# First product in four pieces behind zero matmuls, last stores from two queues: a Strassen encoder-decoder kernel

## The chip, the cores and the metric
The kernel runs on one core of one Trainium2 chip. Times are device microseconds. The time before is 2208.82 us, the median of 3 runs (2208.11 to 2210.19). The trace is of one further execution under the profiler, which took 2215.02 us. The engines are named TensorE (PE for its matmuls, PEld for its weight loads), VectorE (DVE), ScalarE (ACT), GpSimd (POOL) and SyncE (SP). SP, ACT and POOL start DMAs: SP's go to queue q1, ACT's to q10, POOL's to q0. All data and outputs lie in HBM.

## The reference
With 2048 rows, 2 layers of width 1024 and 4096 features, in fp32:

```python
f = jax.nn.relu(jnp.einsum('bld,ldf->bf', x, W_enc) + b_enc)
x_hat = jnp.einsum('bf,lfd->bld', f, W_dec) + b_dec
```

x is (2048, 2, 1024), W_enc (2, 1024, 4096), W_dec (2, 4096, 1024). These are two matrix products: 2048x2048 by 2048x4096, and 2048x4096 by 4096x2048.

## The kernel before
The work is cut into four passes: two for the encoder (halves of the features) and two for the decoder. Each pass is one product of 2048x2048 matrices, done by a Strassen-Winograd scheme on two levels: 7 outer products (1024x1024 blocks), each of 7 inner products of 512x512 blocks. That makes 28 outer and 196 inner products (`PRODUCTS`).

An inner product multiplies a block of the left side ("a") with one of the right side ("w"). A block is 128 partitions x 2048 fp32 (1 MB): `KT` = 4 slices of 128 along the contraction, each with `N` = 512 columns. To keep fp32 accuracy each operand is split: `hi` is the value rounded to fp32r, made by ACT (`make_hi`, lines 568 to 584); `lo` is what is left, made by DVE (`make_lo_a`, `make_lo_w`, lines 640 to 654). The product is w_hi x a_hi + w_hi x a_lo + w_lo x a_hi. This is done in two chunks (`c` = 0, 1) of half a block, `HALF` = 1024 columns, in a ring of 3 chunk buffers. PE waits for both splits of a chunk; then for each of 4 output tiles n it runs 2 slices x 3 terms (lines 764 to 766), 24 matmuls a chunk and 48 a product. Each matmul is 128x128 by 128x512. The accumulators of even and odd products lie in two sets of PSUM banks; ACT or DVE adds or copies each product to a quarter of an output block (`evacuate`).

The other operands of the inner products are sums of the four blocks of an outer operand. DVE makes them in place: on the left side `sum_a` (line 663 S3, line 670 S2, line 675 S1, line 677 S4), on the right `sum_w` (686, 691, 698 and one more). DVE works strictly in the order of steps. In each step it does lo_a of chunk 0, lo_w of chunk 0, lo_a of chunk 1, then `sum_a`, lo_w of chunk 1, `sum_w`, and the evacuation of the step before. So in step 1 the lo_w of chunk 1 stands behind both sums of `sum_a`, and the second of them (line 670) needs the block A22.

At the start, SP loads the first left block in two halves of columns (lines 413, 414), and then A12, W21, A21, W12, W22 and A22 whole (line 397), and then the blocks of the next outer product. ACT loads the first right block in two halves (lines 619, 620) and two biases. PE starts when the first half of both sides is loaded and split. ACT's first operation also loads its table. Later, SP keeps the operands of one outer product ahead; it waits for the splits that free a slot. POOL adds terms to operands in flight and stores with accumulation. Behind the first loads SP puts copies for pre-computed sums (x_sum, w_pre) on the same queue.

At the end, the last inner product's sum is added to two outputs that were read back into two free operand slots (`tail(0)` in a_raw, `tail(1)` in w_raw). DVE does that per 512 columns (line 744), eight operations, alternating between the two; SP stores each to x_hat as it is done (line 458), 256 KB each, and waits for all of them.

Of the kernel before, what the change touches and what calls it, by code (L numbers as in the profile page):

```python
# [6 lines left out]
P = 128  # L7
ROWS, LAYERS, WIDTH, F = 2048, 2, 1024, 4096
D = LAYERS * WIDTH
N = 512  # L10
KT = 4
COLS = KT * N
HALF = COLS // 2
NT = 4
PAIRS = NT // 2

A_SLOTS, W_SLOTS, RING = 6, 6, 3

# [217 lines left out]
def build(nc, xT, w_enc, b_enc, w_dec, b_dec, out):  # L236
# [10 lines left out]
    with ExitStack() as ctx:  # L247
# [10 lines left out]
        w_hi = sb("w_hi", [P, RING, HALF], f32r)  # L258
        w_lo = sb("w_lo", [P, RING, HALF], f32r)
        quarter = [sb(f"quarter{b}", [P, 4, NT * N]) for b in range(2)]  # L260
        b_enc_cols = sb("b_enc_cols", [P, F // P])
        b_dec_cols = sb("b_dec_cols", [P, D // P])
        ps = [ctx.enter_context(nc.psum_tensor(f"ps{i}", [P, 2 * N], f32)) for i in range(2 * PAIRS)]
# [8 lines left out]
        pre_copied = [{b: sem(f"pre_copied{side}_{b}") for b in AT} for side in range(2)]  # L272
        pre_added = [{b: sem(f"pre_added{side}_{b}") for b in AT} for side in range(2)]
        biases_loaded = sem("biases_loaded")
        first_half = [sem("a_first_half"), sem("w_first_half")]
        negated = sem("negated")
        a_summed = sem("a_summed")
        w_summed = sem("w_summed")
# [7 lines left out]
        finished = sem("finished")  # L286
        tail_loaded = [sem(f"tail_loaded{i}") for i in range(2)]
        tail_summed = sem("tail_summed")
        tail_stored = sem("tail_stored")

        def slot(side, u, b):
            return raw[side][:, SLOT[side][u][b], :]
# [87 lines left out]
        def tail(i):  # L380

            side, name = ((0, "spare"), (1, "spare0"))[i]
            return raw[side][:, SLOT[side][OUTERS - 1][name], :], outputs_of(OUTERS - 1)[i][2]

        block = ctx.enter_context(nc.Block())

        @block.sync
        def _(sp):
            def load(u, side, b):
                if u >= OUTERS:  # L390
                    return
                name, (term, _, _) = recipe(u, side)
                s = SLOT[side][u][b]
                wait_source(sp, u, side, term, b)
                if KEPT_BEFORE[side, u, b]:
                    sp.wait_ge(kept[side][s], KEPT_BEFORE[side, u, b])
                sp.dma_start(raw[side][:, s, :], source(u, side, term, b)).then_inc(loaded[side][s], 16)

            def store(u, how, b, c, s):
                if how == FINISH:  # L400
                    sp.wait_ge(finished, FINISHED[u, b, s])
                else:
                    wait_complete(sp, u, b, s)
                i, j = AT[s]
                to = spilled[u // len(OUTER), i, j, :, :] if how == SPILL else result(u, c, s)
                sp.dma_start(to, part(b, s)).then_inc(stored[b][s], 16)

            def copy_pre(p, side, b):
                to, terms = pre_terms(p, side, b)
                wait_source(sp, p * len(OUTER), side, terms[0], b)  # L410
                sp.dma_start(to, source(p * len(OUTER), side, terms[0], b)).then_inc(pre_copied[side][b], 16)

            sp.dma_start(a_raw[:, 0, :HALF], xT[0, 0, 0, 0, :, :HALF]).then_inc(first_half[0], 16)
            sp.dma_start(a_raw[:, 0, HALF:], xT[0, 0, 0, 0, :, HALF:]).then_inc(loaded[0][0], 16)
            for side, b in ((0, "12"), (1, "21"), (0, "21"), (1, "12"), (1, "22"), (0, "22")):
                load(0, side, b)
            for step in range(STEPS):
                u, pos = divmod(step, POSITIONS)
                v = u + 1
                if pos == 0:  # L420
                    if u >= 1 and v < OUTERS:
                        sp.wait_ge(a_split, chunks(u - 1, 6))
                        sp.wait_ge(w_split, chunks(u - 1, 6))
                    load(v, 0, "11")
                    load(v, 1, "11")
                    load(v, 1, "12")
                if pos == 3 and v < OUTERS:
# [12 lines left out]
                for job in OUTPUT_AT.get(step - 1, []):  # L440
                    if job[1] != ONTO:
                        store(*job)
                for p, side, b in PRE_AT.get(step, []):
                    copy_pre(p, side, b)
                if step == PRODUCTS - 5:
                    sp.wait_ge(a_split, chunks(OUTERS - 2, 6))
                    sp.wait_ge(w_split, chunks(OUTERS - 2, 6))
                    for i in range(2):
                        to, c = tail(i)
                        (o, b), (_, s) = {"22": (O5, 1 - main_buffer(OUTERS - 1)), "21": (O4, main_buffer(OUTERS - 1))}[c], LAST_BLOCK  # L450
                        wait_stored(sp, b, s, STORED[of_outer(OUTERS - 1, o), b, s])
                        sp.dma_start(to, result(OUTERS - 1, c, s)).then_inc(tail_loaded[i], 16)
            for n in range(NT):
                for i in range(2):
                    at, c = tail(i)
                    cols = slice(n * N, (n + 1) * N)
                    sp.wait_ge(tail_summed, 2 * n + i + 1)
                    sp.dma_start(result(OUTERS - 1, c, LAST_BLOCK[1])[:, cols], at[:, cols]).then_inc(tail_stored, 16)
            sp.wait_ge(tail_stored, 16 * NT * 2)
            for b in range(2):  # L460
                for s in SUBS:
                    wait_stored(sp, b, s, STORED[OUTERS - 1, b, s])
# [92 lines left out]
        def _(act):  # L555
# [12 lines left out]
            def make_hi(q, c):  # L568
                u, pos = divmod(q, POSITIONS)
                t = 2 * q + c  # L570
                r = t % RING
                cols = slice(c * HALF, (c + 1) * HALF)
                if t >= RING:
                    act.wait_ge(tiles_done, tile_done(t - RING, NT - 1))
                if q == 0 and c == 0:
                    act.wait_ge(first_half[0], 16)
                elif c == 0 or q == 0:
                    wait_operand_a(u, pos)
                act.activation(a_hi[:, r, :], slot(0, u, A_OF[pos])[:, cols], ACT.Copy).then_inc(a_hi_made, 1)  # L579
                if q == 0 and c == 0:  # L580
                    act.wait_ge(first_half[1], 16)
                elif c == 0 or q == 0:
                    wait_operand_w(u, pos)
                act.activation(w_hi[:, r, :], slot(1, u, W_OF[pos])[:, cols], ACT.Copy).then_inc(w_hi_made, 1)  # L584

            def evacuate(q):

# [28 lines left out]
                act.wait_ge(loaded[side][SLOT[side][u][b]], FIRST[side, u, b])  # L616
                act.activation(slot(side, u, b), slot(side, u, b), ACT.Copy, scale=-1.0).then_inc(negated, 1)  # L617

            act.dma_start(w_raw[:, 0, :HALF], w_enc[0, 0, 0, 0, 0, :, :HALF]).then_inc(first_half[1], 16)
            act.dma_start(w_raw[:, 0, HALF:], w_enc[0, 0, 0, 0, 0, :, HALF:]).then_inc(loaded[1][0], 16)  # L620
            act.dma_start(b_enc_cols[:, :], b_enc[:, :]).then_inc(biases_loaded, 16)
            act.dma_start(b_dec_cols[:, :], b_dec[:, :]).then_inc(biases_loaded, 16)
            for step in range(STEPS):
                if step < PRODUCTS:
                    make_hi(step, 0)
                negations(2 * step - 1)
                if step < PRODUCTS:
                    make_hi(step, 1)
                if step == 1:
                    act.wait_ge(biases_loaded, 32)  # L630
# [2 lines left out]
                for job in OUTPUT_AT.get(step, []):  # L633
                    if job[1] == FINISH:
                        finish(*job)
                negations(2 * step)

        @block.vector
        def _(dve):
# [8 lines left out]
            def make_lo_w(q, c):  # L648
                u, pos = divmod(q, POSITIONS)
                t = 2 * q + c  # L650
                r = t % RING
                cols = slice(c * HALF, (c + 1) * HALF)
                dve.wait_ge(w_hi_made, t + 1)
                dve.tensor_tensor(w_lo[:, r, :], slot(1, u, W_OF[pos])[:, cols], w_hi[:, r, :].bitcast(f32), ALU.subtract).then_inc(w_split, 1)  # L654

            def sum_a(u, pos):
                a11, a12, a21, a22 = (slot(0, u, b) for b in A_BLOCKS)
# [52 lines left out]
            def evacuate(q):  # L710
# [9 lines left out]
                for n in range(PAIRS):  # L720
                    cols = slice(2 * n * N, 2 * (n + 1) * N)
                    dve.wait_ge(tiles_done, tile_done(2 * q + 1, 2 * n + 1))
                    dve.tensor_tensor(part(to, s)[:, cols], ps[q % 2 * PAIRS + n][:, :], part(before, s)[:, cols], ALU.add).then_inc(dve_evacs, 1)  # L723

            for step in range(PRODUCTS + 1):
                if step < PRODUCTS:
                    u, pos = divmod(step, POSITIONS)
                    make_lo_a(step, 0)
                    make_lo_w(step, 0)
                    make_lo_a(step, 1)  # L730
                    sum_a(u, pos)
                    make_lo_w(step, 1)
# [12 lines left out]

        @block.tensor
        def _(pe):
            for q in range(PRODUCTS):
                pos = q % POSITIONS
                for c in range(2):  # L750
                    t = 2 * q + c
# [45 lines left out]
```

## Time and profile before

| what | us |
|---|---|
| median of 3 runs | 2208.82 (2208.11 to 2210.19) |
| profiled execution, own time | 2215.02 |
| its span, first to last instruction | 2213.2 |
| PE busy | 2148.8 (97%) |
| DVE busy | 1779.4 (80%) |
| ACT busy | 1140.4 (52%) |
| POOL busy | 171.2 (8%) |
| mean granted clock of TensorE | 0.988 of full |
| HBM traffic | 408.97 MB read, 188.74 MB written |

"Busy" is the time in which an engine had an instruction at work; matmuls are pipelined, so two that overlap count once. A start time is in us from the start of the span. In a timeline the number behind the start is the duration, and what stands in brackets is how long the engine had been idle before and what ended that. The clock column of a window is the share of the full 2.4 GHz that TensorE was granted; a DMA share is the mean busy share of the core's 16 DMA engines.

### The profile page before, as it was taken

To read this page: it belongs to the slowest core of one execution; us is meant where nothing else is said; L and a number is where in the kernel's file an instruction comes from. 1 tells how busy PE (TensorE), PEld (TensorE's weight loads), DVE (VectorE), ACT (ScalarE), POOL (GpSimd) and SP (SyncE) were. 2 spreads that over 40 slices of the span, in tenths; PEclk is the share of its full clock that TensorE was granted. 3 is DMA by queue.
4 is the path that set the end of the run, shared out by engine and by line. 5 is a ranking of instruction groups with operands and counts; after the bars stand their busy time and mean duration, and the time that the engine had idled before them with its cause. 6 is when DMAs were issued, how large, how long until landed. Compare 5 with 4: busy or idle time off the path is not lost.

```text
span 2213.2 us, 23172 instructions
## 1 busy us (share of the span) xinstructions
PE 2148.8 (97%) x9408; PEld 1775.9 (80%) x9408; DVE 1779.4 (80%) x1344; ACT 1140.4 (52%) x1123; POOL 171.2 (8%) x214
## 2 busy tenths in 40 slices
PE   7996999999999979999999999999999999999998
PEld 6885888888888868888888878888888877888886
DVE  7776889888778958988787788889777868888985
ACT  4563444565755535345575644556544444444542
POOL 0110000010100001000000101000000010000110
PEclk9998999999999989999999999999999999999999
DMA  9999656998998989688695998868876599688986
GB/s 338 306 308 280 193 155 194 296 296 280 282 322 256 313 267 252 196 252 270 190 293 171 320 336 239 269 199 252 258 216 183 144 313 284 160 220 223 241 207 147
DMA packets 73579, 548.90 MB, mean 248 GB/s; under 512 B 8769, under 2 KB 8769, under 8 KB 10305
## 3 DMA queue, kind: packets, MB, share of 16 engines
q0 software_dynamic: 30240, 220.21, 45.4%
q1 hardware_dynamic: 42656, 326.13, 37.5%
q8 instruction: 75, 1.23, 0.2%
q10 hardware_dynamic: 576, 1.07, 0.2%
q14 instruction: 32, 0.25, 0.0%
HBM read 408.97 MB, written 188.74 MB: 270 GB/s over the span
## 4 chain that ended last, share of the span: by engine, by line
PE 89%; DMA 6%; issue 2%; DVE 2%; ACT 0%; SPq 0%; DVEq 0%; POOLq 0%
PE ps L764 30%; PE ps L766 30%; PE ps L765 30%; DMA a_raw<-xT 1%; DMA a_raw<-x_sum 1%; DMA f_sum<-a_raw 1%; DMA x_sum<-a_raw 1%; DMA a_raw<-f_sum 1%; DMA a_raw<-f_raw 0%; DVE w_lo L654 0%; DVE a_raw L677 0%; DVE a_lo L646 0%; DVE w_raw L691 0%; DVE quarter L723 0%; ACT a_raw L617 0%
## 5 line engine op out<-in xcount | busy, mean ns | idle before, releaser
L764 PE MATMUL ps<-a_hi,w_hi 128*128 128x512 f32 x3136 | 1227.1, 391 | 54.3 <-issue 27.4
L765 PE MATMUL ps<-a_lo,w_hi 128*128 128x512 f32 x3136 | 1225.3, 391 | 0.0
L766 PE MATMUL ps<-a_hi,w_lo 128*128 128x512 f32 x3136 | 1225.0, 391 | 0.0
L579 ACT ACTIVATE a_hi<-a_raw 128x1024 fp32r<-128x1024 f32 x392 | 415.0, 1059 | 740.4 <-PE ps L766 721.1
L764 PEld LDWEIGHTS ps<-a_hi,w_hi 128*128 128x128 f32 x3136 | 592.3, 189 | 180.1 <-issue 57.2
L646 DVE TENSOR_TENSOR a_lo<-a_raw,a_hi 128x1024 fp32r<-128x1024 f32 x392 | 477.3, 1218 | 311.4 <-ACT a_hi L579 311.4
L766 PEld LDWEIGHTS ps<-a_hi,w_lo 128*128 128x128 f32 x3136 | 592.0, 189 | 123.7
L765 PEld LDWEIGHTS ps<-a_lo,w_hi 128*128 128x128 f32 x3136 | 592.5, 189 | 123.0
L654 DVE TENSOR_TENSOR w_lo<-w_raw,w_hi 128x1024 fp32r<-128x1024 f32 x392 | 477.0, 1217 | 34.4 <-ACT w_hi L584 34.4
L584 ACT ACTIVATE w_hi<-w_raw 128x1024 fp32r<-128x1024 f32 x392 | 410.4, 1047 | 181.7 <-DMA w_raw<-w_pre 52.7
L723 DVE TENSOR_TENSOR quarter<-ps,quarter 128x1024 f32<-128x1024 f32 x328 | 389.5, 1215 | 42.4 <-PE ps L766 42.4
L617 ACT ACTIVATE w_raw<-w_raw 128x2048 f32<-128x2048 f32 x64 | 121.9, 1904 | 21.3 <-DMA w_raw<-w_enc 8.9
L595 ACT ACTIVATE quarter<-ps 128x1024 f32<-128x1024 f32 x62 | 63.7, 1028 | 71.7 <-PE ps L766 71.6
L663 DVE TENSOR_TENSOR a_raw<-a_raw 128x2048 f32<-128x2048 f32 x28 | 64.0, 2284 | 26.9 <-DMA x_sum<-a_raw 19.7
L617 ACT ACTIVATE a_raw<-a_raw 128x2048 f32<-128x2048 f32 x36 | 68.5, 1904 | 28.8 <-DMA a_raw<-f_raw 20.0
L606 ACT ACTIVATE quarter<-quarter,b_enc_cols 128x512 f32<-128x512 f32 x128 | 81.5, 709 | 1.4 <-DMA quarter<-spilled 1.4
L686 DVE TENSOR_TENSOR w_raw<-w_raw 128x2048 f32<-128x2048 f32 x28 | 63.9, 2283 | 1.8 <-DMA w_raw<-w_enc 1.8
L698 DVE TENSOR_TENSOR w_raw<-w_raw 128x2048 f32<-128x2048 f32 x28 | 64.2, 2293 | 1.0
L670 DVE TENSOR_TENSOR a_raw<-a_raw 128x2048 f32<-128x2048 f32 x28 | 63.9, 2282 | 1.2 <-DMA a_raw<-xT 1.2
L691 DVE TENSOR_TENSOR w_raw<-w_raw 128x2048 f32<-128x2048 f32 x28 | 63.9, 2282 | 0.0
L677 DVE TENSOR_TENSOR a_raw<-a_raw 128x2048 f32<-128x2048 f32 x28 | 63.9, 2282 | 0.0
L675 DVE TENSOR_TENSOR a_raw<-a_raw 128x2048 f32<-128x2048 f32 x28 | 63.9, 2281 | 0.0
(26 smaller groups left out, 284.4 us busy)
## 6 DMA issues: line engine op xcount, KB each, us to landing
w_raw<-w_dec SPq DMA_DIRECT2D x48, 1024.0 KB, 13.1
w_raw<-w_enc SPq DMA_DIRECT2D x47, 1024.0 KB, 13.9
a_raw<-f_raw SPq DMA_DIRECT2D x40, 1024.0 KB, 8.5
f_raw<-quarter SPq DMA_DIRECT2D x32, 1024.0 KB, 14.1
a_raw<-xT SPq DMA_DIRECT2D x31, 1024.0 KB, 11.5
x_hat<-quarter POOLq DMA_DIRECT2D x30, 1024.0 KB, 14.9
a_raw<-x_sum SPq DMA_DIRECT2D x24, 1024.0 KB, 8.8
w_raw<-w_enc POOLq DMA_DIRECT2D x24, 1024.0 KB, 13.0
```

The lines of the kernel that those rows point to most:

```text
L579: act.activation(a_hi[:, r, :], slot(0, u, A_OF[pos])[:, cols], ACT.Copy).then_inc(a_hi_made, 1)
L584: act.activation(w_hi[:, r, :], slot(1, u, W_OF[pos])[:, cols], ACT.Copy).then_inc(w_hi_made, 1)
L606: act.activation(tile, tile, ACT.Relu, bias=b_enc_cols[:, at:at + 1]).then_inc(finished, 1)
L617: act.activation(slot(side, u, b), slot(side, u, b), ACT.Copy, scale=-1.0).then_inc(negated, 1)
L646: dve.tensor_tensor(a_lo[:, r, :], slot(0, u, A_OF[pos])[:, cols], a_hi[:, r, :].bitcast(f32), ALU.subtract).then_inc(a_split, 1)
L654: dve.tensor_tensor(w_lo[:, r, :], slot(1, u, W_OF[pos])[:, cols], w_hi[:, r, :].bitcast(f32), ALU.subtract).then_inc(w_split, 1)
L663: dve.tensor_tensor(a21, a11, a21, ALU.subtract).then_inc(a_summed, 1)
L698: dve.tensor_tensor(b11, b22, b11, ALU.subtract).then_inc(w_summed, 1)
L723: dve.tensor_tensor(part(to, s)[:, cols], ps[q % 2 * PAIRS + n][:, :], part(before, s)[:, cols], ALU.add).then_inc(dve_evacs, 1)
L764: pe.matmul(bank, w_hi[:, r, w], a_hi[:, r, x], start=start, stop=False, skip_group_check=True)
L765: pe.matmul(bank, w_hi[:, r, w], a_lo[:, r, x], start=False, stop=False, skip_group_check=True)
L766: last = pe.matmul(bank, w_lo[:, r, w], a_hi[:, r, x], start=False, stop=stop, skip_group_check=True)
```

## The change
Three things are done.

1. The first block of either side is loaded in four pieces of 512 columns (256 KB each) instead of two halves. For the first product alone ACT and DVE split piece by piece (`make_hi_first`, `make_lo_first`), and PE multiplies piece by piece: for each of the four slices it waits for the operands of each of the three terms, and does the 4 output tiles under each (`first_product`). Matmuls and terms are the same 48, in another order.
2. DVE clears a 128x512 tile, and PE multiplies it 20 times with itself into a bank of the second product ahead of the first product.
3. The last block's eight stores are split between SP (those of a_raw) and ACT (those of w_raw).

```diff
+WARM_UP = 20
+        def store_tail(eng, i):
+            at, c = tail(i)
+            for n in range(NT):
+                cols = slice(n * N, (n + 1) * N)
+                eng.wait_ge(tail_summed, 2 * n + i + 1)
+                eng.dma_start(result(OUTERS - 1, c, LAST_BLOCK[1])[:, cols], at[:, cols]).then_inc(tail_stored[i], 16)
...
-            sp.dma_start(a_raw[:, 0, :HALF], xT[0, 0, 0, 0, :, :HALF]).then_inc(first_half[0], 16)
-            sp.dma_start(a_raw[:, 0, HALF:], xT[0, 0, 0, 0, :, HALF:]).then_inc(loaded[0][0], 16)
+            for k in range(KT):
+                cols = slice(k * N, (k + 1) * N)
+                sp.dma_start(a_raw[:, 0, cols], xT[0, 0, 0, 0, :, cols]).then_inc(piece_loaded[0][k] if k < KT - 1 else loaded[0][0], 16)
...
-            for n in range(NT):
-                for i in range(2):
-                    at, c = tail(i)
-                    cols = slice(n * N, (n + 1) * N)
-                    sp.wait_ge(tail_summed, 2 * n + i + 1)
-                    sp.dma_start(result(OUTERS - 1, c, LAST_BLOCK[1])[:, cols], at[:, cols]).then_inc(tail_stored, 16)
-            sp.wait_ge(tail_stored, 16 * NT * 2)
+            store_tail(sp, 0)
+            for i in range(2):
+                sp.wait_ge(tail_stored[i], 16 * NT)
...
+            def make_hi_first(c):
+                for h in range(KT // 2):
+                    k = c * (KT // 2) + h
+                    at, cols = slice(h * N, (h + 1) * N), slice(k * N, (k + 1) * N)
+                    for side, hi, made in ((0, a_hi, a_hi_made), (1, w_hi, w_hi_made)):
+                        act.wait_ge(piece_loaded[side][k] if k < KT - 1 else loaded[side][0], 16)
+                        act.activation(hi[:, c, at], raw[side][:, 0, cols], ACT.Copy).then_inc(made if h else piece_hi[side], 1)
...
-            act.dma_start(w_raw[:, 0, :HALF], w_enc[0, 0, 0, 0, 0, :, :HALF]).then_inc(first_half[1], 16)
-            act.dma_start(w_raw[:, 0, HALF:], w_enc[0, 0, 0, 0, 0, :, HALF:]).then_inc(loaded[1][0], 16)
+            for k in range(KT):
+                cols = slice(k * N, (k + 1) * N)
+                act.dma_start(w_raw[:, 0, cols], w_enc[0, 0, 0, 0, 0, :, cols]).then_inc(piece_loaded[1][k] if k < KT - 1 else loaded[1][0], 16)
...
+            store_tail(act, 1)
...
+            def make_lo_first(c):
+                for h in range(KT // 2):
+                    k = c * (KT // 2) + h
+                    at, cols = slice(h * N, (h + 1) * N), slice(k * N, (k + 1) * N)
+                    for side, hi, lo, made, split in ((0, a_hi, a_lo, a_hi_made, a_split), (1, w_hi, w_lo, w_hi_made, w_split)):
+                        dve.wait_ge(made if h else piece_hi[side], c + 1)
+                        dve.tensor_tensor(lo[:, c, at], raw[side][:, 0, cols], hi[:, c, at].bitcast(f32), ALU.subtract).then_inc(split if h else piece_lo[side], 1)
...
+            dve.memset(warm[:, :].bitcast(f32), 0.0).then_inc(warm_ready, 1)
...
+            def first_product():
+                for k in range(KT):
+                    c, h = divmod(k, KT // 2)
+                    at = slice(h * N, (h + 1) * N)
+                    for term in range(3):
+                        if term == 0:
+                            for side, made in ((0, a_hi_made), (1, w_hi_made)):
+                                pe.wait_ge(made if h else piece_hi[side], c + 1)
+                        if term == 1:
+                            pe.wait_ge(a_split if h else piece_lo[0], c + 1)
+                        if term == 2:
+                            pe.wait_ge(w_split if h else piece_lo[1], c + 1)
+                        for n in range(NT):
+                            bank = ps[n // 2][:, n % 2 * N:(n % 2 + 1) * N]
+                            w = slice(h * N + n * P, h * N + (n + 1) * P)
+                            a, b = ((a_hi, w_hi), (a_lo, w_hi), (a_hi, w_lo))[term]
+                            last = pe.matmul(bank, b[:, c, w], a[:, c, at], start=k == 0 and term == 0,
+                                             stop=k == KT - 1 and term == 2, skip_group_check=True)
+                            if h and term == 2:
+                                last.then_inc(tiles_done, 1)
+
+            pe.wait_ge(warm_ready, 1)
+            for _ in range(WARM_UP):
+                pe.matmul(ps[PAIRS][:, :N], warm[:, :P], warm[:, :], start=True, stop=True, skip_group_check=True)
+            first_product()
+            for q in range(1, PRODUCTS):
```

In step 0 ACT and DVE call the new functions for both chunks in place of the old ones; from step 1 on nothing is changed.

## Rows read from the trace of the kernel before

**Rows 1.** The page's part 1: busy us (share of span) xinstructions, per engine.
```profile
PE 2148.8 (97%) x9408; PEld 1775.9 (80%) x9408; DVE 1779.4 (80%) x1344; ACT 1140.4 (52%) x1123; POOL 171.2 (8%) x214
```
**Rows 2.** Waits of PE, whole span: waiter, releaser: us in total, times, longest.
```profile
PE ps L764 <- issue: 27.4, 4, 12.8
PE ps L764 <- DVE w_lo L654: 26.9, 4, 14.8
```
**Rows 3.** Timeline of PE, 0 to 48 us: start, duration, what [idle before].
```profile
10.69 0.77 PE L764 MATMUL ps<-a_hi,w_hi 128*128 128x512 f32 x1 [10.69 <-DVE w_lo L654]
11.26 0.63 PE L765 MATMUL ps<-a_lo,w_hi 128*128 128x512 f32 x1
...
16.68 0.39 PE L766 MATMUL ps<-a_hi,w_lo 128*128 128x512 f32 x1
16.91 0.40 PE L764 MATMUL ps<-a_hi,w_hi 128*128 128x512 f32 x1
...
35.30 0.47 PE L764 MATMUL ps<-a_hi,w_hi 128*128 128x512 f32 x1
...
42.02 0.47 PE L764 MATMUL ps<-a_hi,w_hi 128*128 128x512 f32 x1 [1.02 <-DVE w_lo L654]
```
**Rows 4.** Timeline of DVE, 0 to 48 us.
```profile
16.02 1.23 DVE L654 TENSOR_TENSOR w_lo<-w_raw,w_hi 128x1024 fp32r<-128x1024 f32 x1 [1.35 <-ACT w_hi L584]
...
24.89 2.29 DVE L670 TENSOR_TENSOR a_raw<-a_raw 128x2048 f32<-128x2048 f32 x1 [1.19 <-DMA a_raw<-xT]
27.10 1.22 DVE L654 TENSOR_TENSOR w_lo<-w_raw,w_hi 128x1024 fp32r<-128x1024 f32 x1
...
33.97 1.22 DVE L654 TENSOR_TENSOR w_lo<-w_raw,w_hi 128x1024 fp32r<-128x1024 f32 x1
...
40.66 1.22 DVE L654 TENSOR_TENSOR w_lo<-w_raw,w_hi 128x1024 fp32r<-128x1024 f32 x1
```
**Rows 5.** Windows: stretch, length, busy (xcount) PE, PEld, DVE, ACT, POOL, clock, DMA, GB/s.
```profile
10.70:16.40 5.70, 5.70 (x14) 4.44 (x15) 3.86 (x4) 2.92 (x3) 0.00 (x0) 1.00 1.02 421
194.60:198.30 3.70, 0.09 (x1) 0.00 (x0) 1.23 (x2) 2.32 (x3) 0.00 (x0) 0.88 1.00 421
198.40:204.20 5.80, 5.80 (x14) 4.54 (x15) 5.80 (x4) 4.04 (x6) 0.00 (x0) 0.50 0.71 292
```
**Rows 6.** The chain of work that ended last: start, us, what.
```profile
4.94 19.92 DMA a_raw<-xT
...
96.72 1.07 ACT a_hi L579
...
128.93 30.33 DMA a_raw<-x_sum
```
**Rows 7.** First loads: windows as in rows 5, ACT's timeline, issues to landing.
```profile
2.00:6.00 4.00, 0.00 (x0) 0.00 (x0) 0.00 (x0) 1.28 (x1) 0.00 (x0) 1.00 0.78 226
6.00:9.00 3.00, 0.00 (x0) 0.00 (x0) 0.81 (x1) 1.90 (x2) 0.00 (x0) 1.00 1.04 404
...
7.10 1.06 ACT L579 ACTIVATE a_hi<-a_raw 128x1024 fp32r<-128x1024 f32 x1 [2.65 <-DMA a_raw<-xT]
...
a_raw<-xT SPq DMA_DIRECT2D x2, 512.0 KB, 7.3
```
**Rows 8.** The end: timeline, windows, DMA queues from 2203 and from 2206.5.
```profile
2203.72 0.68 DVE L744 TENSOR_TENSOR w_raw<-ps,w_raw 128x512 f32<-128x512 f32 x1
...
2207.83 0.63 SPq L458 DMA_DIRECT2D x_hat<-w_raw  x1
...
2203.00:2206.00 3.00, 0.07 (x1) 0.00 (x0) 1.33 (x3) 0.00 (x0) 0.00 (x0) 1.00 0.97 216
2206.00:2209.00 3.00, 0.00 (x0) 0.00 (x0) 0.00 (x0) 0.00 (x0) 0.00 (x0) 0.81 1.03 354
2209.00:2212.00 3.00, 0.00 (x0) 0.00 (x0) 0.00 (x0) 0.00 (x0) 0.00 (x0) 0.50 0.90 305
...
q0 software_dynamic: 68, 0.53, 85.1%
q1 hardware_dynamic: 57, 0.12, 11.5%
...
DMA packets 880, 1.60 MB, mean 356 GB/s; under 512 B 99, under 2 KB 99, under 8 KB 880
```

More of the change, by code:

```diff
@@ L260, in build @@
         quarter = [sb(f"quarter{b}", [P, 4, NT * N]) for b in range(2)]
+        warm = sb("warm", [P, N], f32r)
         b_enc_cols = sb("b_enc_cols", [P, F // P])
@@ L274, in build @@
         biases_loaded = sem("biases_loaded")
-        first_half = [sem("a_first_half"), sem("w_first_half")]
+        piece_loaded = [[sem(f"a_piece_loaded{k}") for k in range(KT - 1)], [sem(f"w_piece_loaded{k}") for k in range(KT - 1)]]
+        piece_hi = [sem("a_piece_hi"), sem("w_piece_hi")]
+        piece_lo = [sem("a_piece_lo"), sem("w_piece_lo")]
+        warm_ready = sem("warm_ready")
         negated = sem("negated")
@@ L288, in build @@
         tail_summed = sem("tail_summed")
-        tail_stored = sem("tail_stored")
+        tail_stored = [sem(f"tail_stored{i}") for i in range(2)]
         def slot(side, u, b):
@@ L574, in make_hi @@
                     act.wait_ge(tiles_done, tile_done(t - RING, NT - 1))
[L575 to L577 removed]
+                if c == 0:
                     wait_operand_a(u, pos)
                 act.activation(a_hi[:, r, :], slot(0, u, A_OF[pos])[:, cols], ACT.Copy).then_inc(a_hi_made, 1)
[L580 to L582 removed]
+                if c == 0:
                     wait_operand_w(u, pos)
                 act.activation(w_hi[:, r, :], slot(1, u, W_OF[pos])[:, cols], ACT.Copy).then_inc(w_hi_made, 1)
+            def make_hi_first(c):
[5 more added lines that the diff above has]
+                        act.activation(hi[:, c, at], raw[side][:, 0, cols], ACT.Copy).then_inc(made if h else piece_hi[side], 1)
             def evacuate(q):
@@ L623, in _ @@
             for step in range(STEPS):
-                if step < PRODUCTS:
+                if step == 0:
+                    make_hi_first(0)
+                elif step < PRODUCTS:
                     make_hi(step, 0)
                 negations(2 * step - 1)
-                if step < PRODUCTS:
+                if step == 0:
+                    make_hi_first(1)
+                elif step < PRODUCTS:
                     make_hi(step, 1)
@@ L727, in _ @@
                     u, pos = divmod(step, POSITIONS)
-                    make_lo_a(step, 0)
-                    make_lo_w(step, 0)
-                    make_lo_a(step, 1)
+                    if step == 0:
+                        make_lo_first(0)
+                        make_lo_first(1)
+                    else:
+                        make_lo_a(step, 0)
+                        make_lo_w(step, 0)
+                        make_lo_a(step, 1)
                     sum_a(u, pos)
-                    make_lo_w(step, 1)
+                    if step > 0:
+                        make_lo_w(step, 1)
                     sum_w(u, pos)
@@ L747, in _ @@
         def _(pe):
-            for q in range(PRODUCTS):
+            def first_product():
[23 more added lines that the diff above has]
+            for q in range(1, PRODUCTS):
                 pos = q % POSITIONS
```

## The prediction

> **What bounds the kernel now.** I read the page's busy line first: TensorE (PE) is busy for 2148.8 us of a span of 2213.2 us [rows 1]. Its idle time, 64.4 us, is what a change that removes no matmul can win. The waits of PE say where it lies: 27.4 us behind "issue" in 4 waits and 26.9 us behind a w_lo split in 4 more [rows 2]; the rest, some 10 us, follows the last matmul. The longest waits, 14.8 and 12.8 us, stand in the middle of the kernel. The change touches only the first wait (PE's first matmul comes at 10.69 us) and the stretch behind the last matmul.
>
> Third, the timeline of PE at the start. The first matmul starts at 10.69 and the next at 11.26; until 16.4 PE takes 14 matmuls in 5.7 us, 0.43 us each, the pace of 1.2 GHz, though the clock column says 1.00 for that stretch [rows 3, 5]; from 16.68 on one takes 0.23 us. Two later rows matter more: the third product begins at 35.30 and its second half only at 42.02, after 1.02 us of waiting for the w_lo split of line 654 [rows 3].
>
> Fourth, who holds that split back. VectorE (DVE) does line 654 at 40.66, and from 24.89 on it has no gap at all: line 670 at 24.89 had waited 1.19 us for the load of a_raw from xT, then lines 654, 686, 691, 646, 654, 646, 675, 677 and again 654 stand end to end [rows 4]. The chain of waits agrees: its first long piece is that DMA, 4.94 to 24.86, and it comes back to PE only at 42.02 [rows 3, 6]. From there it runs on PE to 96.7 and then by ScalarE, DVE and DMAs (30.33 us of a_raw<-x_sum from 128.93) [rows 6]. So the time from 42.02 to the end is tied to the landing of the eighth load (A22), not to PE's first matmul.
>
> **The change, part by part.**
> *Warm-up.* One memset on DVE (nearest rows: an operation on 128x512 takes 0.68 us [rows 8]; DVE is idle then) and 20 matmuls of zeros. PE is free from about 1 us. At 0.43 us each they end at 9.5; if full speed comes as late after the first matmul as before [rows 5], 13 are slow, 7 take 0.23, and they end near 8.1. They write a bank that the second product opens anew, so nothing is queued behind them but the first product.
>
> *First product in quarters.* Before, the first halves (512 KB each) let ScalarE start at 7.10 [rows 7]. A quarter is half of that, so I put its landing near 5.3, from 226 GB/s over 2 to 6 us [rows 7]: 524 KB for both sides are there 2.3 us after the transfers begin, plus about 1 us for completion. ScalarE and DVE then do eight operations each on 512 columns instead of four on 1024; at DVE's 0.68 us for 512 against 1.22 for 1024 [rows 4, 8] that is 0.6 us more in sum, hidden, because a quarter's 12 matmuls take PE 2.7 us and its two splits 1.4. PE begins real work at 8.1 to 9.5 and at 0.23 a matmul has its 48 done at 19.0 to 20.4. Before, it was 14 slow and 34 fast from 10.69, 24.2. The first product is thus done 3.8 to 5.2 us earlier.
>
> *What is late next.* The second product's first half needs the w_lo made at 16.02 to 17.24 [rows 4], early enough; PE ends it at 24.4 to 25.8. Its second half needs the w_lo of 27.10, which stands on DVE behind line 670 and so behind A22 [rows 4]. It comes at 28.32, or later if A22 does. PE waits 2.5 to 4 us. The half ends near 33.8, PE waits for the split that DVE ends at 35.19 (33.97 and 1.22 [rows 4]), and then for the one of 40.66. All 3.8 to 5.2 us are given back in three waits before 42.02. This step I cost at nothing gained.
>
> *The eighth load.* It moves behind 8.4 MB in all, and the DMA engines are at a share of 1.04 from 6 us on and 0.78 before [rows 7], so their pace sets A22. The first 2.1 MB now go in rows of 2 KB instead of 4 KB. The trace has 2 KB rows only at the end, as stores: 356 GB/s [rows 8], against 404 for 4 KB loads [rows 7]. 2.1 MB take 5.9 us by the one and 5.2 by the other: +0.7. Low end: no cost, 0; a gain I exclude, since the bytes and the order stay. High end: in the ramp (2 to 6 us) a packet costs what it costs now, so only 0.45 of 0.90 MB arrive there, and the missing 0.45 MB cost 1.3 more: +2.0. I take +0.8, near the store row, as most of the 2.1 MB move after the ramp. SyncE (SP) issues two DMAs more, some 0.4 us each, ahead of its six other loads, ScalarE two more ahead of its biases; the queues are never empty then, so I cost that at nothing. Were that cover gone it would be 0.9. DVE's chain, PE's restart, the x_sum and w_pre copies behind A22 on the same queue and all that follows shift by the same 0.8.
>
> *The clock in the new wait.* After an idle stretch in the middle PE runs at half clock for a while: 14 matmuls in 5.8 us from 198.40 at a granted 0.50, behind a wait of 3.7 us [rows 5], which is 14 x 0.20 = 2.8 us lost. If the wait at 25 to 29 us does the same, 48 matmuls from 29.1 end at 40.0 + 2.8 = 42.8, exactly when the shifted split comes (42.02 + 0.8). It costs 0 to 0.3; I take 0.1. The Trainium skill, "TensorE: Matmul & The Clock Gate", section "HAM oscillation — how this bites in real kernels", says that a matmul engine made to wait for a DMA between bursts falls back to the half clock and starts the next burst slow; by it this wait would be slow with certainty, and the sum would be 0.2 us higher. The row at 198.40 behaves so.
>
> *Stores of the last block.* The last 512-column sum is at 2203.72 to 2204.40, and SP is busy issuing until 2208.46 (2207.83 and 0.63) [rows 8]. With ScalarE taking every second store, all eight are issued by about 2205. But the DMA engines are at 0.97, 1.03 and 0.90 of their time in the three stretches from 2203 to 2212 [rows 8]; the 0.90 is the end running out. Until about 2206 the accumulating POOL stores hold them: q1 has 57 packets at 11.5% beside q0's 85.1% [rows 8], one small packet for each long one. A third queue gets the new stores more turns there, and the POOL stores then finish later by as much: the sum of work is the same. I take -0.1, bounds -0.9 (if two queues together reach 404 GB/s, the 2.0 MB left at 2206 take 4.9 instead of 5.6 us, and 0.2 us of it less imbalance at the end) and +0.3 (imbalance). The Trainium skill, "DMA: Bandwidth & Descriptors", section "Issuing engines are not separate DMA queues", says that all issuers share the same 16 DMA engines, and that a second issuer saves only sequencer time. The shares agree; a sum by issue time instead is the second rival.
>
> **Sum.** 0 from the start, +0.8 from the load, +0.1 from the clock, -0.1 from the stores: +0.8. Against the profiled execution's own 2215.02 (span 2213.2 and 1.8 around it) that is 2215.8. The median of the runs shown is 2208.82, 6.2 below; the terms lie in stretches that every execution has, so I add the same there: 2209.6.
>
> **Rivals.**
> *The start's gain goes through.* All 5.3 us of the early first product reach the end: 2208.8 - 5.3 = 2203.5. For it: PE is 97% busy. Against it: the 1.02 us wait at 42.02 and DVE's unbroken row from 24.89. Chance 0.09.
> *The tail is bound by issue.* The last issue ends at 2205.0 instead of 2208.46: -3.4, with +0.8 before it 2206.2. For it: SP is issuing without pause. Against it: DMA shares near 1. Chance 0.09.
> *Small rows are slow throughout (the other side).* In the first loads a 2 KB packet costs what a 4 KB one does. By 6 us 0.45 MB are there, the other 1.65 MB at 202 GB/s take 8.2 us, so they end at 14.2 instead of 9.0: A22 lands 5.2 later and with it everything, 2214.0. By a straight line between that and my +0.7 it decides against me from +4.4, where a 2 KB packet keeps over nine tenths of a 4 KB packet's time. Against it: 356 GB/s with 2 KB stores. Chance 0.06.
> *The stalls in the middle move.* They are 14.8 and 12.8 us of DMA contention [rows 2]; a shift that isn't rigid can change one by 3 or 4 us either way, as one half-clock stretch of 2.8 does. The same kernel's executions differ by 6.2 us here. Chance 0.11, with a third of it over 4.4 us.
> That the warm-up does not speed the clock changes nothing: it is covered by the same waits.
>
> **How the numbers follow.** The forecast has 0.65: 2208.3 to 2211.2 by its own bounds. What this kernel's measurement can tell from no change is 0.2%, 4.4 us: faster is below 2204.4, slower above 2213.2. Faster: 0.09 of the first rival and 0.03 of the others' ends, 0.12. Slower: 0.06 and 0.02, 0.08. The rest, 0.80, is the same. The range takes in the second rival and the moving stalls, and leaves out most of the first and the third: 2204.8 to 2212.6.
>
> **What would show it.** Right: PE's first product ends near 20, PE waits 2.5 to 4 us for line 654 before 29 and again before 35 and 42, A22's DVE line 670 starts at about 25.7 instead of 24.89, PE restarts near 42.8; the end comes 9 to 10 us after the last matmul with DMA shares near 1. Wrong: line 670 earlier than 24.89, no wait near 42 (first rival), or DMA shares well under 0.9 in the tail and an end 3 us nearer to the last matmul (second), or line 670 near 30 (third).

## The result, and the profile after

The changed kernel takes 2212.62 us (median of 22 runs, 2208.78 to 2217.76); the kernel before, in as many runs beside it, 2208.52 us (2207.01 to 2211.47). The ratio is 1.0016, 95% interval 1.0009 to 1.0022, that is 3.5 us slower (2.0 to 4.9). I had forecast 2209.6, or 0.8 us slower; the direction is right, the size is not. The profiled executions (2214.44 after, 2215.02 before) don't show the difference, and further down it turns out why one trace can't. One execution of the first experiment's kernel (5621.9 us) and one of the kernel before beside it (3989.69 us) were disturbed and are left out of the ratios below; the first was the profiled one, so the rows of that kernel aren't read.

The busy line of the changed kernel, then the waits of PE over its whole span (waiter, releaser, total, times, longest); they answer to [rows 1] and [rows 2].

```profile
PE 2155.4 (97%) x9428; PEld 1780.6 (80%) x9428; DVE 1780.6 (80%) x1349; ACT 1140.7 (52%) x1127; POOL 171.6 (8%) x214
...
PE ps L825 <- issue: 26.1, 4, 13.0
PE ps L825 <- DVE w_lo L675: 19.9, 3, 13.9
PE ps L807 <- DVE warm L754: 1.5, 1, 1.5
```

PE is busy 6.6 us longer, 7.1 of it zeros. The wait of 10.69 us at the start is gone, and the time is no shorter. The timelines of PE and DVE in the first 50 us of the changed kernel say why; they answer to [rows 3] and [rows 4]. Line 807 are the zeros, 800 the first product, 825 to 827 the other products, 699 what was line 670 (it needs A22), 675 what was 654.

```profile
1.46 7.12 PE L807 MATMUL ps<-warm 128*128 128x512 f32 x20 [1.46 <-DVE warm L754]
8.41 1.07 PE L800 MATMUL ps<-a_hi,w_hi 128*128 128x512 f32 x4
...
19.29 0.40 PE L825 MATMUL ps<-a_hi,w_hi 128*128 128x512 f32 x1
...
30.18 0.77 PE L825 MATMUL ps<-a_hi,w_hi 128*128 128x512 f32 x1 [5.27 <-DVE w_lo L675]
...
33.72 0.40 PE L827 MATMUL ps<-a_hi,w_lo 128*128 128x512 f32 x1
...
43.74 0.47 PE L825 MATMUL ps<-a_hi,w_hi 128*128 128x512 f32 x1 [0.73 <-DVE w_lo L675]
...
26.61 2.29 DVE L699 TENSOR_TENSOR a_raw<-a_raw 128x2048 f32<-128x2048 f32 x1 [4.31 <-DMA a_raw<-xT]
28.82 1.22 DVE L675 TENSOR_TENSOR w_lo<-w_raw,w_hi 128x1024 fp32r<-128x1024 f32 x1
...
42.38 1.22 DVE L675 TENSOR_TENSOR w_lo<-w_raw,w_hi 128x1024 fp32r<-128x1024 f32 x1
```

The first product is done at 19.3. In the trace of before the second product starts at 24.42 (the prediction had worked out 24.2), so the first product ends 5.1 us earlier. Then PE stands still for 5.27 us, because DVE stood still for 4.31 us for A22; before, DVE waited 1.19 us for it [rows 4]. PE's last restart at the start comes at 43.74 instead of 42.02 [rows 3]: 1.72 later, exactly as much later as line 699 starts. The clock gained is lost again in the same place: PE runs the stretch from 30.18 at half pace until 33.7. The windows of the changed kernel (columns as in [rows 5]):

```profile
30.20:33.60 3.40, 3.40 (x8) 2.72 (x9) 3.37 (x2) 0.00 (x0) 0.00 (x0) 0.50 1.16 494
33.80:37.20 3.40, 3.40 (x17) 2.75 (x16) 3.40 (x4) 2.60 (x3) 0.46 (x1) 1.00 0.70 294
...
2.00:6.00 4.00, 4.00 (x11) 3.08 (x10) 0.00 (x0) 0.96 (x1) 0.00 (x0) 1.00 0.78 211
6.00:9.00 3.00, 3.00 (x14) 2.46 (x13) 2.00 (x4) 2.52 (x5) 0.00 (x0) 1.00 1.07 385
...
2203.00:2206.00 3.00, 0.00 (x0) 0.00 (x0) 1.19 (x2) 0.00 (x0) 0.00 (x0) 1.00 0.97 230
2206.00:2209.00 3.00, 0.00 (x0) 0.00 (x0) 0.00 (x0) 0.00 (x0) 0.00 (x0) 0.83 1.04 367
2209.00:2212.00 3.00, 0.00 (x0) 0.00 (x0) 0.00 (x0) 0.00 (x0) 0.00 (x0) 0.50 0.73 266
```

Eight matmuls in the first 3.4 us, seventeen in the next. The loads move 211 and 385 GB/s where they moved 226 and 404 [rows 7]. That is 0.12 MB less by 9 us, worth 0.3 us, and so does not explain 1.72 us. The sixteen DMA engines taken one by one do. Each ends its share of A22 on its own, and the trace has the sixteen landings (us from the start of the span, worked out from the landing records):

```
A22 lands at:          first    median   15th     last
before                 24.22    24.42    24.75    24.87
changed kernel         24.32    24.58    25.65    26.59
```

Half of the engines are late by no more than 0.2 us; the last landing is 1.7 us later than before, the 15th 0.9. A block is there when its slowest engine is done. The gap opens within the first block: the last landing of the a pieces is 0.3, 1.1 and 2.1 us behind the median for the second, third and fourth piece (the last share of the fourth lands at 11.35, the 15th at 10.43), and it is 2.0 us for A12 and for every block of SP's that follows up to A22. The records don't name the engines; that it is one and the same engine that stays behind is read from this constant gap.

The end: from the last matmul's start to the end of the span it is 10.2 us, before 10.5. SP and ACT have issued their eight stores by 2205.07 instead of 2208.46, and the DMA engines are as full as in [rows 8].

### The profile page after: what moved, and what is told of

Read it like the earlier page. It is cut to its first block, busy times and chain, and to the rows that moved or that the text cites. A ratio compares the mean times of both kernels' runs of the same rounds, so it can differ in the third digit from the quotient of the medians.

```text
span 2212.6 us, 23228 instructions
## 1 busy us (share of the span) xinstructions
PE 2155.4 (97%) x9428; PEld 1780.6 (80%) x9428; DVE 1780.6 (80%) x1349; ACT 1140.7 (52%) x1127; POOL 171.6 (8%) x214
## 4 chain that ended last, share of the span: by engine, by line
PE 92%; DMA 4%; issue 2%; DVE 1%; SPq 0%; ACT 0%; DVEq 0%; POOLq 0%
PE ps L825 31%; PE ps L827 31%; PE ps L826 31%; DMA a_raw<-xT 1%; DMA a_raw<-x_sum 1%; DMA x_sum<-a_raw 1%; DVE w_lo L675 0%; DVE a_raw L706 0%; DVE w_raw L720 0%; DVE a_lo L667 0%; SPq L410 0%; DVE a_raw L704 0%; DVE a_raw L699 0%; DVE quarter L752 0%; DVE w_raw L715 0%
```

## The experiments

All times are ratios to the kernel before on the same chip, with a 95% interval; 0.001 is 2.2 us.

**The change without its third part.** The last stores go back to SP alone:

```diff
-            store_tail(sp, 0)
+            for n in range(NT):
+                for i in range(2):
...
-            store_tail(act, 1)
```

> The change without its third part: pieces, zero matmuls and the piecewise first product stay, all eight last stores are issued by SP again. Theory (the start is what costs, through the eighth load): line 670's work starts near 26.6 and PE restarts near 43.7 as in the changed kernel, and the time is 2 to 5 us over before, ratio 1.0009 to 1.0022. Rival (the second queue at the end costs half of it): the time is at most 2 us over before, with the same 43.7.

1.0021 (1.0012 to 1.0030), by the interval 2.6 us or more over before. The whole slowdown is there without the second queue at the end: the rival falls.

**Only the third part.**

> The kernel before with only the third part of the change: the last block's stores issued by SP and ScalarE. Theory (the DMA engines are full there): within 0.5 us of before, ratio 0.9998 to 1.0002, PE restarts at 42.0. Rival (the second queue costs): 2 us slower. Other rival (the end is bound by issue): up to 3.4 us faster.

1.0003 (0.9994 to 1.0012). No difference that can be measured, and the 3.4 us of an end bound by issue are excluded. A cost of 2 us, the first rival, lies just inside this interval; it is the run before that speaks against it. In its profile SP and ACT issue four stores each. Their timelines, and two windows at the end:

```profile
2196.52 4.55 SPq L390 DMA_DIRECT2D x_hat<-a_raw  x4
2197.12 4.64 ACTq L390 DMA_DIRECT2D x_hat<-w_raw  x4
...
2203.00:2206.00 3.00, 0.00 (x0) 0.00 (x0) 0.00 (x0) 0.00 (x0) 0.00 (x0) 0.71 1.01 339
2206.00:2209.00 3.00, 0.00 (x0) 0.00 (x0) 0.00 (x0) 0.00 (x0) 0.00 (x0) 0.50 0.83 281
```

The last issue ends at 2201.76, and the DMA engines then have more than 6 us of work left.

**Only the zero matmuls.** The memset and the 20 matmuls are put ahead of the kernel before.

> The kernel before with only the zero matmuls. The first product then runs at full clock from 10.7 and ends near 21.6 instead of 24.2; the loads are as before. Theory (the eighth load sets everything): line 654 still ends at 41.9, PE restarts at 42.0, the time is within 0.5 us of before. Rival (zero matmuls or the longer wait behind them cost through the clock): 2 us slower. Rival (an early first product pays): 2.6 us faster.

1.0005 (0.9996 to 1.0014): no gain. The 2.6 us of the second rival are excluded, the cost of 2 us of the first isn't. The timeline of PE:

```profile
1.46 7.39 PE L754 MATMUL ps<-warm 128*128 128x512 f32 x20 [1.46 <-DVE warm L728]
10.91 0.47 PE L771 MATMUL ps<-a_hi,w_hi 128*128 128x512 f32 x1 [2.06 <-DVE w_lo L657]
28.65 0.47 PE L771 MATMUL ps<-a_hi,w_hi 128*128 128x512 f32 x1 [1.17 <-DVE w_lo L657]
35.49 0.47 PE L771 MATMUL ps<-a_hi,w_hi 128*128 128x512 f32 x1 [1.12 <-issue]
42.21 0.47 PE L771 MATMUL ps<-a_hi,w_hi 128*128 128x512 f32 x1 [1.02 <-DVE w_lo L657]
```

The first product runs at full pace (0.23 us a matmul from 10.91), and two new waits, 1.17 and 1.12 us, hand the gain back before 42.21.

**Only the pieces of the load.** Four DMAs a side, but split and multiplied in halves (the cut shows SP's side; ACT's is alike, and a split waits for both pieces of its half):

```diff
-            sp.dma_start(a_raw[:, 0, :HALF], xT[0, 0, 0, 0, :, :HALF]).then_inc(first_half[0], 16)
-            sp.dma_start(a_raw[:, 0, HALF:], xT[0, 0, 0, 0, :, HALF:]).then_inc(loaded[0][0], 16)
+            for k in range(KT):
+                cols = slice(k * N, (k + 1) * N)
+                sp.dma_start(a_raw[:, 0, cols], xT[0, 0, 0, 0, :, cols]).then_inc(piece_loaded[0][k] if k < KT - 1 else loaded[0][0], 16)
```

> The kernel before with the first blocks loaded in four pieces a side, but split and multiplied in halves as before, no zero matmuls. Theory (2 KB rows and four more issues slow the loads): line 670 starts 1.7 us later than 24.89, PE restarts 1.7 later than 42.02, and the time is 1.7 to 4 us over before. Rival (what costs is the piecewise product, the idle PE or its clock): line 670 within 0.3 of 24.89 and the time within 0.5 us of before.

1.0014 (1.0005 to 1.0023). DVE and PE of this kernel:

```profile
26.76 2.29 DVE L674 TENSOR_TENSOR a_raw<-a_raw 128x2048 f32<-128x2048 f32 x1 [2.13 <-DMA a_raw<-xT]
...
43.89 0.47 PE L768 MATMUL ps<-a_hi,w_hi 128*128 128x512 f32 x1 [1.00 <-DVE w_lo L658]
```

With the piecewise product, the zeros and the second queue all gone, the slowdown and both late rows are still there. Its A22 lands from 24.30 (first engine) over 24.81 (median) to 26.73 (last). The pieces are the cause of both late rows, and the time of this kernel is over before by 1.1 to 5.1 us.

**Rows or number of DMAs.** Two kernels were to tell them apart. The first keeps eight DMAs and 4 KB rows:

```diff
+                rows, cols = slice(k % 2 * 64, (k % 2 + 1) * 64), slice(k // 2 * HALF, (k // 2 + 1) * HALF)
+                sp.dma_start(a_raw[rows, 0, cols], xT[0, 0, 0, 0, rows, cols]).then_inc(...)
```

> The kernel with only four pieces a side, but each piece is 64 partitions by 1024 columns: as many DMAs and the same bytes, in rows of 4 KB. Split and multiplied in halves, no zero matmuls. Theory (rows of 2 KB delay the slowest DMA engine): A22 lands near 24.9, line 670 starts within 0.3 us of 24.89 and the time is within 0.7 us of before. Rival (the number of DMAs does it): line 670 near 26.6, time 1.7 to 4 us over before.

1.0021 (1.0012 to 1.0030), A22 at 27.84. Neither expectation holds, and the experiment doesn't decide between them, as it changed a third thing, the number of partitions that a DMA writes. Its window and its two queues from 6 to 9 us (packets, MB, share of 16 engines):

```profile
6.00:9.00 3.00, 0.00 (x0) 0.00 (x0) 0.00 (x0) 0.89 (x1) 0.00 (x0) 1.00 1.04 224
...
q10 hardware_dynamic: 111, 0.36, 56.0%
q1 hardware_dynamic: 96, 0.31, 47.6%
```

The engines are full at 224 GB/s, where [rows 7] has 404: loads into 64 of the 128 partitions run at about half the rate. The Trainium skill, "SBUF — State Buffer", section "Door 1: The DMA port swizzle", says that partitions 0 to 63 reach only 8 of the 16 memory ports that DMAs write through, and gives about 218 GB/s for it; the row's 224 agrees. Here all engines are late, and evenly: A22's first landing is at 27.16, the 15th at 27.82, the last at 27.84. So eight DMAs by themselves leave no engine behind, at least not at this halved rate. As a dose it is of use: A22 3.0 us later, time 4.6 us longer (2.7 to 6.6).

The second keeps two DMAs a side of 512 KB and has rows of 2 KB, by taking every second slice (the cut shows the a side; w is alike, and the first split waits for both DMAs):

```diff
+                to = a_raw[:, 0, :].rearrange("p (k h n) -> p k h n", h=2, n=N)[:, :, h, :]
+                of = xT[0, 0, 0, 0].rearrange("p (k h n) -> p k h n", h=2, n=N)[:, :, h, :]
```

> The kernel before with the first blocks loaded in two DMAs a side as before, but each takes every second slice of 512 columns, so its rows are 2 KB; the split waits for both. Read by the landing of A22 alone (the first product starts late, near 13, and PE's restart is then about 43 in any case). Theory (rows of 2 KB make one DMA engine late): A22's last engine lands near 26.6, its first near 24.3, as in the changed kernel. Rival (the eight DMAs in place of four do it): A22 lands at 24.9, first and last engine 0.65 us apart.

One execution, under the profiler. It took 2214.79 us, but its first product starts only at 15.35 (expected near 13), so neither its time nor PE's restart is compared. Landings of A22:

```
A22 lands at:          first    median   15th     last
two DMAs, 2 KB rows    24.51    24.83    25.10    25.28
eight DMAs of pieces   24.30    24.81    25.81    26.73
before                 24.22    24.42    24.75    24.87
```

The third line is the kernel with only the pieces. The rows cost 0.3 to 0.4 us, evenly over all engines. Part of it may be scatter: three other traces in which the first blocks are loaded as before have the last landing at 24.90, 24.91 and 25.05. The remaining 1.3 to 1.5 us are the straggling engine: in all three profiles with column pieces the last landing is 0.9 to 1.0 us behind the 15th and 1.9 to 2.2 behind the median, and in no other. It takes more than rows of 2 KB, as four DMAs with them have none, and the kernel of eight DMAs with 4 KB rows into 64 partitions has none either. So my theory holds for at most 0.4 of 1.7 us, and the rival, the number alone, isn't shown for the rest: what is shown is that eight DMAs of 2 KB rows together leave an engine behind. Why they do isn't shown.

**A late A22 by itself.** 0.72 MB more on SP's queue, otherwise the kernel before:

```diff
+            sp.dma_start(more[:, :], xT[1, 1, 1, 1, :, :1408]).then_inc(more_loaded, 16)
```

> The kernel before with one more load of 0.72 MB (rows of 5.6 KB) behind the first halves, into a tile that nobody reads: A22 lands 1.7 us later on every DMA engine alike, nothing else is changed. Theory (the whole rest shifts rigidly): PE restarts at 43.7 and the time is 1.7 us over before, ratio 1.0008. Rival (a late A22 costs more than itself, because transfers in the middle meet otherwise): 3 to 4.5 us over before, ratio 1.0014 to 1.0020, like the changed kernel. Then the excess is not due to the uneven engines.

1.0006 (0.9998 to 1.0015), or 1.3 us (-0.4 to 3.3).

```profile
26.66 2.29 DVE L674 TENSOR_TENSOR a_raw<-a_raw 128x2048 f32<-128x2048 f32 x1 [3.77 <-DMA a_raw<-xT]
...
43.80 0.47 PE L768 MATMUL ps<-a_hi,w_hi 128*128 128x512 f32 x1 [1.02 <-DVE w_lo L658]
```

The same DVE and PE rows as in the changed kernel, to 0.1 us, from an even delay (A22's first landing is at 26.02, its last at 26.64): A22 sets PE's restart. The time fits a rigid shift of 1.7. It doesn't fit most of the 3 to 4.5 us of the rival, but reaches 3.3.

**No change at all.**

> The kernel before, unchanged, to see what the comparison gives for no change. Ratio 1.0000 within 0.0009, restart at 42.0; its profile shows how far the waits in the middle (14.9 us at 187.6, 13.0 at 823.5 in the first trace) move from execution to execution. If they move by 1 to 2 us, the excess of one profile over another says nothing.

0.9996 (0.9987 to 1.0004). The waits of PE at 185, 197, 822, 1285 and 1827 us in this trace of the same program:

```profile
PE ps L764 <- DVE w_lo L654: 12.1, 1, 12.1
PE ps L764 <- issue: 4.6, 1, 4.6
PE ps L764 <- issue: 12.6, 1, 12.6
PE ps L764 <- issue: 4.0, 1, 4.0
PE ps L764 <- issue: 5.9, 1, 5.9
```

In the first trace they were 14.8, 3.7, 12.8, 5.2 and 5.7. The same kernel's waits in the middle differ by 3 us in sum from one execution to the next, as much as the change is worth. A single profile of each can't show it. The rows on which the readings above rest do agree to 0.1 us: A22 lands at 24.91 (24.87 in the first trace), line 670 starts at 24.94 (24.89) and PE restarts at 42.07 (42.02). That restart is the same although TensorE's full pace came 2 us earlier here, after 9 slow matmuls instead of 14: a wait of 0.82 us at 35.35 took the gain, one more sign that A22 and not PE sets the restart.

**A22 loaded earlier.** If the last load sets PE's restart, then it need not be the last. In the order of SP's loads A22 goes ahead of W12 and W22:

```diff
-            for side, b in ((0, "12"), (1, "21"), (0, "21"), (1, "12"), (1, "22"), (0, "22")):
+            for side, b in ((0, "12"), (1, "21"), (0, "21"), (0, "22"), (1, "12"), (1, "22")):
```

In the kernel before, twice:

> The kernel before with the same edit, A22 ahead of W12 and W22. Theory: the splits are early, so the second half of the third product follows without a wait, at 40.8 instead of 42.02; PE's late start is now the bound, and the time falls by 1.2 us, ratio 0.9994. Rival (the order of loads does not matter): ratio 1.0000 and a wait at 42.

> The kernel before with A22 ahead of W12 and W22 once more, to put the gain of 1.2 us on a second measurement. Theory: ratio 0.9990 to 0.9996, no wait of PE before 180 us. Rival (it was chance): 1.0000.

0.9992 (0.9983 to 1.0001) and 0.9989 (0.9980 to 0.9998): medians 2207.60 and 2207.37 us, by the ratios faster by 1.8 and 2.4 us (the theory had 1.2; the first interval just takes in no change, the second doesn't). Behind its first matmul PE has no wait before 170 us in either trace. The second half of the third product starts at 40.46 and 39.52, 1.6 and 2.5 us before 42.02; the two differ because full pace came after 11 and after 7 slow matmuls. In the second of them:

```profile
22.39 2.29 DVE L670 TENSOR_TENSOR a_raw<-a_raw 128x2048 f32<-128x2048 f32 x1
...
38.16 1.22 DVE L654 TENSOR_TENSOR w_lo<-w_raw,w_hi 128x1024 fp32r<-128x1024 f32 x1
...
39.52 0.47 PE L764 MATMUL ps<-a_hi,w_hi 128*128 128x512 f32 x1
```

DVE no longer waits ahead of line 670, the split of the third product's second half ends 2.5 us earlier than before, and PE takes it without a wait. This version is faster than both kernels, by 0.1% of the one before.

In the changed kernel:

> The changed kernel with one edit: SP loads A22 ahead of W12 and W22 instead of behind them. Theory (PE's early start is worth nothing only because DVE's chain waits for A22 as the last load): line 699 starts near 21.6 instead of 26.61, DVE then waits for W22 at about 26.6 and has two operations less (3.4 us) behind it, PE restarts at 40.4 instead of 43.74, and the time is about 3.3 us under the changed kernel, 0 to 1.5 under before. Rival (the early start does no good anywhere): the time stays where the changed kernel is, ratio 1.0016.

1.0001 (0.9992 to 1.0010), PE restarts at 41.04 (the theory had 40.4). Against the changed kernel's 1.0016 that is 3.3 us better, as forecast: the order of the loads takes back what the pieces cost, and no more.

With the zeros only:

> The kernel before with zero matmuls and with A22 ahead of W12 and W22, first blocks loaded in halves. Theory: the first product ends near 21.7, the splits come for a restart at 38.8, and the time falls by about 3.2 us, ratio 0.9985: here the clock gained at the start goes through. Rival (zero matmuls are worth nothing): as the kernel before with only A22 moved.

```profile
10.76 0.47 PE L771 MATMUL ps<-a_hi,w_hi 128*128 128x512 f32 x1 [2.51 <-DVE w_lo L657]
38.78 0.47 PE L771 MATMUL ps<-a_hi,w_hi 128*128 128x512 f32 x1 [0.58 <-DVE w_lo L657]
```

0.9997 (0.9989 to 1.0006). PE restarts at 38.78 as worked out, 3.2 us earlier than before, and yet the time falls by 0.7 us at most likely and by 2.4 at best. My expectation of 0.9985 is missed. The gain reaches 38.78 and isn't at the end. The traces show where it can be lost: in PE's first long wait in the middle. When PE comes to it and when it goes on, in us:

```
                               PE stops   PE goes on   waited
before                          172.9      187.6        14.8
before, unchanged, once more    172.9      185.0        12.1
only the third part             172.9      186.7        13.8
only the zero matmuls           173.0      184.2        11.2
A22 earlier                     171.3      183.3        12.0
A22 earlier, once more          170.4      184.8        14.4
A22 earlier, and zeros          169.6      184.7        15.1
more bytes                      174.6      185.4        10.8
changed kernel                  174.6      188.5        13.9
only the pieces                 174.7      188.8        14.1
```

In all ten traces PE stops 130.8 us after its start on the second half of the third product, to 0.1 us: so far everything shifts rigidly. It doesn't go on so. With A22 earlier and the zeros PE stopped 3.3 us earlier than in the two traces of the kernel before, and went on 2.9 us before the first and 0.3 us before the second of them; it stopped 0.7 us earlier than with A22 earlier alone, once more, and went on 0.1 us earlier. But the same program's two traces already lie 2.6 us apart in the middle column, so one trace each doesn't prove that the zeros' gain is always lost here, and where it goes stays open.

## Why the prediction was right, and where not

*Which row sets the end of the start.* Right. PE's first product came 5.1 us earlier (forecast 3.8 to 5.2, from 24.2 where the trace has 24.4), and it was all given back before PE's restart; the runs with zeros alone and with more bytes alone show it from both sides.

*The waits on the way.* The first was forecast at 2.5 to 4 us and is 5.27, as A22 was later than I had it. I had a second at 35: there is none, since PE at half pace from 30.18 came to that point late enough. The third was there, 0.73 us.

*The clock in the new wait.* Forecast: it falls, and costs 0 to 0.3. PE ran at 0.50 for 3.4 us, 8 matmuls where the forecast took 14, and it cost nothing, as PE waited again at 43.74. What the Trainium skill, "TensorE: Matmul & The Clock Gate", section "HAM oscillation — how this bites in real kernels", says of waits for a DMA between bursts held for this wait. In the run with zeros alone the new waits of 1.17 and 1.12 us were each followed by full pace.

*The eighth load.* This is the term that was mis-sized: +0.8 forecast, +1.72 measured (my bounds were 0 to 2.0). I had worked it out from the mean rate, 356 against 404 GB/s, as if all DMA engines shared one pace. The rows of 2 KB by themselves cost at most 0.4. What I left out is the spread: with pieces the slowest engine of sixteen is 2.0 us behind the median instead of 0.45, and a block waits for the slowest. I had costed the four added issues at nothing because the queues are never empty, which looks only at issue time; the loss of one engine isn't an issue time, and whether it comes of the number of DMAs isn't shown. My bounds took the 1.72 in, but not for this reason.

*A rigid shift.* I carried the load's delay to the end one to one. Even 1.72 us explains half of the measured 3.5; the interval starts at 2.0, just over it. With the pieces the runs gave 1.0014, 1.0016 and 1.0021, and with an even delay of 1.7 us 1.0006, whose interval reaches 1.0015. So the pieces may have a further cost of about 2 us, or it may be the scatter. The table above hints at where it would be: with pieces and with more bytes PE stops at the same 174.6 to 174.7, but goes on at 188.5 and 188.8 against 185.4. The table shows that the kernel doesn't shift rigidly from this wait on; whether the pieces cost more there, these runs can't settle. The range, 2204.8 to 2212.6, ends where the measured median lies, and the forecast's own bounds, 2208.3 to 2211.2, lie under it: that the range held is owed to the width added for the rivals, and is in part luck.

*The first quarter.* Forecast to land near 5.3; it landed at 5.46 (a) and 5.65 (w). But ACT began only at 6.34, which I had not seen. ACT's timeline in the changed kernel:

```profile
0.75 2.33 ACTq L636 DMA_DIRECT2D w_raw<-w_enc  x4
...
5.04 1.28 ACT L599 ACT_TABLE_LOAD   x1 [5.04 <-issue]
6.34 0.63 ACT L599 ACTIVATE a_hi<-a_raw 128x512 fp32r<-128x512 f32 x1
```

It issues four loads and two biases until 5.02, and then loads its table. The zeros ran until 8.4 anyway, so it cost nothing here.

*The stores.* Right: no gain from the second queue that could be measured, and the end comes 10.2 us after the last matmul's start (forecast 9 to 10). The rule of the Trainium skill, "DMA: Bandwidth & Descriptors", section "Issuing engines are not separate DMA queues", that a second issuer saves only sequencer time agrees with the run of the third part alone: the issues ended earlier and the time stayed.

*The rivals.* The start's gain did not go through (its 5.3 us is a slip: the prediction's own range ends at 5.2), the end is not bound by issue, and 2 KB rows are not slow throughout (385 GB/s). That the stalls in the middle move was the one I should have given more weight: they do, by 3 us without any change. The prediction puts them down to DMA contention: while PE stands still the engines are full (a share of 1.03 from 170 to 187 us in the trace of before), but no run changed that traffic, so the cause is argued and not shown.

## What to carry to other kernels

Before an engine is started earlier, follow the chain from the next wait that it will meet: here that was the last of eight loads, and moving that load forward by two places gained 2 us where the whole change lost 3.5. When a load is cut into more DMAs with shorter rows, look at the landing of its slowest engine, not at the rate of all. And compare traces only where two executions of the same program agree.

## What the runs showed of the hardware

- Each load has sixteen landings, one for each DMA engine's share. A gap that opens early stays: the slowest and the median landing were 2.0 us apart for A22 in the changed kernel and 0.45 before, and equally far apart in the five blocks that SP loads ahead of it.
- Eight column pieces with 2 KB rows left a straggler (three profiles); four DMAs with 2 KB rows, and eight DMAs with 4 KB rows into 64 partitions, left none (one profile each).
- Loads into 64 partitions each moved 224 GB/s with the engines at a share of 1.04; loads into 128 partitions with the same 4 KB rows moved 404 at the same share [rows 7].
- Two store queues with 2 KB rows moved 368 GB/s together in the changed kernel (2206.5 to 2211), one 356 [rows 8]; in both cases the engines' share was about 1.
- In the changed kernel TensorE fell to 0.50 behind a wait of 5.27 us. Behind waits of 2.51 us (zeros and A22 earlier), 2.06, 1.17 and 1.12 us (only the zeros) and 1.02 us (before) it went on at full pace.
- In two executions of the same kernel full pace came after 14 and after 9 slow matmuls, and the waits in the middle differed by 3 us in sum.
